# Experts' routing weights through chip memory and DMA instead of a matmul per pair, with the experts' SiLU and its weighted form in PSUM

## The chip, the cores and the metric

The kernel runs as one program on one core of a Trainium2 chip. The metric is the device time of one execution in microseconds; lower is better. TensorE is called PE below, VectorE DVE, ScalarE ACT, GpSimd POOL, and the SyncE queue that issues all transfers SP.

## The reference

One transformer block on 256 tokens of width 256: a cross attention over 4096 context rows, a self attention whose weights are a difference of two softmaxes, and a mixture of experts. Only the last part is changed. It is, cut to what matters:

```
probs  = softmax(xf @ router_w + router_b)            # 256 tokens x 64 experts
tw, ti = top_k(probs, 8);  tw = tw / sum(tw)
for e in 64 experts:                                  # hidden width 64
    h    = silu(xf @ W1[e] + B1[e]) @ W2[e] + B2[e]
    cw   = sum(where(ti == e, tw, 0))                 # the token's weight for e, mostly 0
    out += cw[:, None] * h
out += sum over 2 shared MLPs (hidden width 512) of silu(xf @ SW1 + SB1) @ SW2 + SB2
```

All 64 experts are computed for all tokens, and the weight `cw` (0 for experts that are not among a token's eight) is multiplied in.

## The kernel before, in words

The program is written by hand, engine by engine: each engine has its own list of instructions in a fixed order, and semaphores tie the lists together. Nothing is scheduled automatically. The first 420 us are the cross attention, then comes the self attention, and from about 470 us the last layer norm, the router and the mixture.

**Router.** PE multiplies the normed tokens by `rw` (L1281, L1282). DVE and ACT then make the softmax and the top eight for two tiles of 128 tokens, one after the other: `for t in range(TT)` at L925 to L934, eight small DVE steps per tile, the last of which writes `cw` (128 tokens x 64 experts). DVE splits `cw` into a rounded part and a rest (`cwcat`, L936, L937), PE transposes it (L1316), and DVE copies it out as `cwT`, 128 rows (64 experts, twice) x 256 tokens (L939).

**Units.** The mixture's hidden width is cut into 40 units of 128 rows: units 0 to 7 are the shared MLPs, units 8 to 39 the 32 pairs of experts. `hidden(u)` (L1284 to L1308) is the first product: six matmuls in float32r, since both operands are split into a high and a low part, into one of three PSUM banks (u % 3). For a pair a seventh matmul (L1308) follows: `sel`, a matrix of ones that POOL builds (L471), times `cwT` spreads the two experts' weights over their 64 rows each, into another of three PSUM banks. ACT takes the SiLU of the first product into SBUF (`sil`, L690). DVE multiplies the weight in twice, once rounded to float32r (`hidh`, L947) and once in full (`hid`, L948), and subtracts (`hidl`, L950). PE then makes the second product of the pair, called out(u) below, with `hidh`, `hidl` and the split `w2hl`: six matmuls into the accumulator `ACC` (L1340). A shared unit has no weight: its second product takes `sil` as it is.

PE's order is `hidden(0)`, `hidden(1)`, and then for every u: `hidden(u + 2)`, out(u). ACT rounds the next pair's `w2` between the SiLUs (L479 is the helper that does every copy), POOL makes its low part (L473). PE holds short rows of dummy matmuls (`idle`, L964) at the places where it waits for long.

Of the kernel before, what the change touches and what calls it, by code (L numbers as in the profile page):

```python
# [34 lines left out]
AH, AD = 16, 16  # L35
# [61 lines left out]

def build(nc, x, ctxT, wq, wk, wv, wo, awq, awk1, awk2, awv, awo, lam_in, signs_in, rw, rb, w1, b1, w2, b2, sw1, sb1, sw2, sb2, out):
    with ExitStack() as ctx:
# [28 lines left out]
        def sem(name):  # L128
            return ctx.enter_context(nc.semaphore(name))
# [47 lines left out]
        sil = take("sil", [P, FR, TOK])  # L177
        hid = take("hid", [P, FR, TOK])
        hidh = take("hidh", [P, FR, TOK], F32R)
# [11 lines left out]
        cw = take("cw", [P, TT, E])  # L191
        cwcat = take("cwcat", [P, TT, 2, E], F32R)
        cwT = take("cwT", [2 * E, TOK], F32R)
        take, again = region(16 * KB)
# [6 lines left out]
        again()  # L201
        sel = take("sel", [2 * E, E, EH], F32R)
        take, again = region(8 * KB)
# [48 lines left out]
        identr = sb("identr", [P, P], F32R)  # L252
        sel1 = sb("sel1", [2 * E, E])
        lam_row = sb("lam_row", [1, AH])
# [13 lines left out]
        b1_sb = sb("b1_sb", [P, PAIRS])  # L268
        b2_sb = sb("b2_sb", [2 * E, D])
        sb1_sb = sb("sb1_sb", [P, SHT])  # L270
# [39 lines left out]

        w1_hi, w1_split, x_high, x_split, r_psum, rmax_ready, rexp_ready, cw_ready, cw_split, cwT_psum, cwT_ready = (sem(n) for n in ("w1_hi", "w1_split", "x_high", "x_split", "r_psum", "rmax_ready", "rexp_ready", "cw_ready", "cw_split", "cwT_psum", "cwT_ready"))
        w2_hi, w2_split, hid_hi = sem("w2_hi"), sem("w2_split"), sem("hid_hi")
        sel_ready, vs_zero, rdenT_ready = sem("sel_ready"), sem("vs_zero"), sem("rdenT_ready")
        h_psum, h_act, cw_psum, h_scaled, ffn_out, f_psum, res_ready = (sem(n) for n in ("h_psum", "h_act", "cw_psum", "h_scaled", "ffn_out", "f_psum", "res_ready"))
        vstep = sem("vstep")
        SMALL = 8

# [12 lines left out]
        def _(sp):  # L330
# [15 lines left out]
            sp.dma_start(b1_sb[:], b1).then_inc(small_in, 16)  # L346
            for part in range(2):
                sp.dma_start(b2_sb[part * E:part * E + E, :], b2).then_inc(small_in, 16)
            sp.dma_start(sb1_sb[:], sb1).then_inc(small_in, 16)
# [22 lines left out]
        def _(pool):  # L372
# [14 lines left out]
            nc.gpsimd.tensor_copy(identr[:], ident[:]).then_inc(const_ready, 1)  # L387
            nc.gpsimd.tensor_tensor(sel1[:], ident[:, 0:E], ident[:, E:2 * E], op=ALU.add).then_inc(const_ready, 1)

# [87 lines left out]
        def _(act):  # L477
# [204 lines left out]
            for u in range(UNITS):  # L682
                act.wait_ge(h_psum, u + 1)
                if u >= FR:
                    if u - FR < SHT:
                        act.wait_ge(ffn_out, u - FR + 1)
                    else:
                        act.wait_ge(h_scaled, u - FR - SHT + 1)
                bias = sb1_sb[:, u:u + 1] if u < SHT else b1_sb[:, u - SHT:u - SHT + 1]
                nc.scalar.activation(sil[:, u % FR, :], (S[0][:, 0, 0:TOK], S[0][:, 1, 0:TOK], S[1][:, 0, 0:TOK])[u % FR], ACT.Silu, bias=bias).then_inc(h_act, 1)  # L690
# [7 lines left out]
        def _(dve):  # L698
            steps = [0]

            def step(ins):

                steps[0] += 1
                ins.then_inc(vstep, 1)
                dve.wait_ge(vstep, steps[0])
# [219 lines left out]
            for t in range(TT):  # L925
# [8 lines left out]
                nc.vector.tensor_scalar(cw[:, t, :], kept[:, t, :], r8[:, t:t + 1], None, ALU.mult).then_inc(cw_ready, 1)  # L934
            dve.wait_ge(cw_ready, TT)
            step(nc.vector.tensor_copy(cwcat[:, :, 0, :], cw[:]))  # L936
            nc.vector.tensor_tensor(cwcat[:, :, 1, :], cw[:], cwcat[:, :, 0, :].bitcast(F32), op=ALU.subtract).then_inc(cw_split, 1)  # L937
            dve.wait_ge(cwT_psum, 1)
            nc.vector.tensor_copy(cwT[:], MX[:, 1, 0:TOK]).then_inc(cwT_ready, 1)  # L939
            for p in range(PAIRS):  # L940
                u = SHT + p
                dve.wait_ge(cw_psum, p + 1)
                dve.wait_ge(h_act, u + 1)
                if p >= FR:
                    dve.wait_ge(ffn_out, u - FR + 1)
                spread = (S[1][:, 1, 0:TOK], MX[:, 0, 0:TOK], MX[:, 1, 0:TOK])[p % FR]
# [10 lines left out]
        def _(pe):  # L957
# [16 lines left out]
            xnT_banks = [MX[:, c, 0:TOK] for c in range(CT)]  # L974
            pe.wait_ge(const_ready, 7)
            transposed(xn, xnT_banks, xn_ready, TT, xnT_psum)
# [307 lines left out]
            def hidden(u):  # L1284
# [108 lines left out]
```

## Time and profile before

| | |
|---|---|
| median of 3 runs | 547.6 us (546.82 to 547.85) |
| profiled execution, its own time | 548.93 us |
| its span (first to last instruction) | 547.1 us |
| mean granted PE clock | 0.968 of full speed |
| PE busy | 513.9 us (94%) |
| DVE busy | 343.5 us (63%) |
| ACT busy | 289.8 us (53%) |
| POOL busy | 326.1 us (60%) |

The span is what the profiler saw of the core; the execution's own time has 1.8 us around it. Busy times are sums over all instructions of an engine; which engine sets the time in a stretch is read from the stretch. Matmuls overlap in the records, so the time that one costs in a closed row of them is the distance from one start to the next, not its own duration. The granted clock is given in parts of 2.4 GHz: 1.00 is 2.4 GHz, 0.50 is 1.2 GHz.

### The profile page before, as it was taken

Reading aid. Unit: us, or ns where it says so; the run is one execution under the profiler, and the core shown is the slowest. Engines: PE = TensorE matmul, PEld = TensorE weight load, DVE = VectorE, ACT = ScalarE, POOL = GpSimd, SP = SyncE. Lnnn points to the kernel's source line nnn. Section 1 sums busy time; section 2 is a strip of 40 time slices with the busy share of each in tenths; the row PEclk is TensorE's granted clock in tenths of the full one; section 3 lists DMA queues with packets and bytes.
Section 4 is the critical chain, followed back from the end, with each engine's and each line's share of the span. In section 5 each row is a group of like instructions: output and inputs, shape, how many; then the busy total and the mean of one; then the engine's idle time right before and its main releaser. Section 6 shows DMA issues by size and latency. Waiting matters only on the chain.

```text
span 547.1 us, 7073 instructions
## 1 busy us (share of the span) xinstructions
PE 513.9 (94%) x2587; PEld 328.0 (60%) x2587; DVE 343.5 (63%) x511; ACT 289.8 (53%) x497; POOL 326.1 (60%) x217
## 2 busy tenths in 40 slices
PE   4999999999999999999999999999997787899997
PEld 3778775455445455445455455556476544799996
DVE  3388884666755777754777741533345997337885
ACT  2867735434367645357855355445537885134542
POOL 2433526877777998878998878676769200112441
PEclk9999999999999999999999999999999575999999
DMA  6222002000000000000000452000191000000000
GB/s 211 78 77 78 1 1 93 1 0 2 0 0 1 2 0 0 2 0 1 1 2 0 155 202 104 1 0 2 39 366 58 1 1 1 1 1 1 2 2 19
DMA packets 11642, 20.59 MB, mean 38 GB/s; under 512 B 1110, under 2 KB 7896, under 8 KB 11224
## 3 DMA queue, kind: packets, MB, share of 16 engines
q1 hardware_dynamic: 11608, 20.15, 10.7%
q8 instruction: 20, 0.33, 0.2%
q14 instruction: 14, 0.11, 0.1%
HBM read 19.88 MB, written 0.26 MB: 37 GB/s over the span
## 4 chain that ended last, share of the span: by engine, by line
PE 78%; DVE 10%; ACT 5%; DMA 4%; issue 1%; SPq 1%; POOL 0%; DVEq 0%; ACTq 0%
PE ACC L1121 19%; PE S L1110 11%; PE S L1111 11%; PE MX L1014 6%; PE ACC L1340 5%; PE S L1296 5%; PE MX L1029 4%; PE S L1052 4%; DVE mpart L759 4%; PE S L1064 3%; DMA sw_sb<-sw_dram 2%; PE S L983 2%; ACT ex L646 2%; DMA wq_sb<-wq_dram 1%; PE MX L1252 1%
## 5 line engine op out<-in xcount | busy, mean ns | idle before, releaser
L417 POOL TENSOR_TENSOR sum_p<-sum_p,probs 128x512 f32<-128x512 f32 (+1 forms) x124 | 220.4, 1777 | 55.5 <-ACT probs L570 39.9
L570 ACT ACTIVATE probs<-S 128x1024 f32<-128x1024 f32 x128 | 126.2, 1026 | 130.9 <-PE S L1111 127.3
L759 DVE TENSOR_REDUCE mpart<-MX 128x2 f32<-128x1024 f32 x112 | 137.0, 1223 | 74.6 <-PE MX L1014 45.2
L1121 PE MATMUL ACC<-probs,V 128*64 128x512 f32 x512 | 123.5, 604 | 0.0
L1110 PE MATMUL S<-Q,K 128*128 128x512 f32 x256 | 103.9, 406 | 3.0 <-ACT Q L479 2.5
L1111 PE MATMUL S<-Q,K 65*128 65x512 f32 x256 | 101.4, 396 | 0.0
L804 DVE TENSOR_TENSOR ACC<-ACC,probs 128x512 f32<-128x512 f32 x65 | 45.2, 696 | 37.1 <-ACT probs L570 37.0
L1110 PEld LDWEIGHTS S<-Q,K 128*128 128x128 f32 x256 | 48.4, 189 | 27.1 <-issue 5.7
L1121 PEld LDWEIGHTS ACC<-probs,V 128*64 128x64 f32 x512 | 31.2, 136 | 54.0 <-issue 41.8
L1111 PEld LDWEIGHTS S<-Q,K 65*128 65x128 f32 x256 | 48.6, 190 | 9.1
L473 POOL TENSOR_TENSOR w2hl<-w_sb,w2hl 128x256 fp32r<-128x256 f32 x32 | 23.5, 740 | 37.3 <-ACT w2hl L479 37.3
L399 POOL TENSOR_TENSOR cl<-raw,ch 128x1024 fp32r<-128x1024 f32 x8 | 19.1, 2390 | 40.7 <-ACT ch L479 40.7
L1014 PE MATMUL MX<-K,Q 128*128 128x512 f32 x102 | 35.6, 431 | 1.9 <-DVE mpart L759 1.9
L1014 PEld LDWEIGHTS MX<-K,Q 128*128 128x128 f32 x102 | 16.7, 188 | 25.1 <-DVE mpart L759 21.9
L394 POOL TENSOR_TENSOR rstd<-var_eps,minus_half 128x2 f32<-128x2 f32 x3 | 2.1, 702 | 49.5 <-DVE var_eps L722 49.5
L1029 PE MATMUL MX<-K,Q 64*128 64x512 f32 x122 | 30.5, 495 | 0.2 <-ACT Q L479 0.2
L1029 PEld LDWEIGHTS MX<-K,Q 64*128 64x128 f32 x122 | 11.4, 183 | 31.5 <-DVE mpart L759 23.0
L690 ACT ACTIVATE sil<-S,b_sb 128x256 f32<-128x256 f32 x32 | 15.2, 475 | 27.9 <-PE S L1296 27.9
L1340 PE MATMUL ACC<-w2hl,hidh 128*128 128x256 f32 x128 | 24.4, 284 | 0.4 <-DVE hidl L950 0.4
L479 ACT ACTIVATE K<-kraw 64x512 fp32r<-64x512 f32 x38 | 23.7, 625 | 0.7
L1238 PE MATMUL MX<-ident,at 128*128 128x128 f32 x48 | 12.8, 397 | 8.8 <-DVE at L899 6.2
L452 POOL TENSOR_TENSOR w1l<-w_sb,w1h 128x1024 fp32r<-128x1024 f32 x8 | 18.6, 2366 | 3.0 <-ACT w1h L479 3.0
(217 smaller groups left out, 899.4 us busy)
## 6 DMA issues: line engine op xcount, KB each, us to landing
w_sb<-w_dram SPq DMA_DIRECT2D x2, 4096.0 KB, 13.8
raw<-ctxT_dram SPq DMA_DIRECT2D x8, 512.0 KB, 3.6
sw_sb<-sw_dram SPq DMA_DIRECT2D x2, 1024.0 KB, 14.3
wq_sb<-wq_dram SPq DMA_DIRECT2D x1, 1024.0 KB, 7.0
wo_sb<-wo_dram SPq DMA_DIRECT2D x1, 1024.0 KB, 4.9
awk_sb<-awk_dram SPq DMA_DIRECT2D x2, 512.0 KB, 5.4
awq_sb<-awq_dram SPq DMA_DIRECT2D x1, 512.0 KB, 4.0
xs<-x_dram SPq DMA_DIRECT2D x1, 256.0 KB, 2.7
```

The source lines that it names most:

```text
L417: nc.gpsimd.tensor_tensor(total[:, cols], total[:, cols], probs[:, T % RING, cols], op=ALU.add).then_inc(psum_added, 1)
L479: return nc.scalar.activation(dst, src, ACT.Copy, scale=scale)
L570: nc.scalar.activation(probs[:, T % RING], S[T % 2].rearrange("p u q -> p (u q)"), ACT.Exp, scale=XSCALE).then_inc(probs_ready, 1)
L759: nc.vector.tensor_reduce(mpart[:, c, 2 * u:2 * u + 2], src[:], AX.X, ALU.max).then_inc(mx_reduced, 1)
L804: nc.vector.tensor_tensor(ACC[:, 1, :], ACC[:, 1, :], probs[:, T % RING, 0:CHUNK], op=ALU.add).then_inc(vsum, 1)
L1014: last = mm(MX[:, w, :], Q1[g % 2][:, q:q + P], K1[g % 2][:, c * CHUNK:(c + 1) * CHUNK], start=True, stop=True)
L1029: last = mm(dst[:, w, :], Q1[g % 2][rows, q:q + P], K[g % 2][rows, c * CHUNK:(c + 1) * CHUNK], start=True, stop=True)
L1110: mm(S[T % 2][:, half, :], K1[g % 2][:, keys], Q1[g % 2][:, cols], start=True, stop=False)
L1111: last = mm(S[T % 2][:, half, :], K2[g % 2][0:HD + 1, keys], Q2[g % 2][0:HD + 1, cols], start=False, stop=True)
L1121: last = mm(ACC[HD * b:HD * b + HD, 0, :], V[:, t, g * HD:g * HD + HD], probs[:, T % RING, b * 512:b * 512 + 512], start=(t == 0), stop=(t ...
L1296: last = mm(dst, w, a, start=(k == 0), stop=(k == len(terms) - 1))
L1340: last = mm(ACC[:, t, 0:D], a[:, t * P:t * P + P], w, start=False, stop=(u == UNITS - 1 and k == len(terms) - 1))
```

## The change

The matmul at L1308 goes, and with it `sel`, `sel1`, `cwcat` and POOL's work for them. The weights get to the experts' rows in another way. PE transposes `cw` itself (64 experts x 256 tokens), DVE copies it to SBUF, SP writes it to a scratch tensor `cw_scratch` in the chip's memory, waits for that, and reads it back 32 times: each DMA takes the rows of two experts (2 x 256 values) and writes them into 64 partitions of `spread`, so that two DMAs fill the weights of two pairs. `spread` holds 16 pairs; the second half of the DMAs waits until DVE is through with the slot. The transposes stand at `u == CW_AT` with `CW_AT = 0`; they stood at u = 4.

ACT writes the SiLU of a pair into the first half of the PSUM bank that took the spread weights before (`routed(p)[0]`), DVE writes the weighted form into the second half (`routed(p)[1]`) instead of `hid` in SBUF, and reads it from there for `hidl`. The shared units' SiLU stays in SBUF. `b2` is loaded once instead of twice, and its product has 64 rows instead of 128.

```
+SLOTS_CW = 16
+BATCHES = SLOTS_CW // 2
+CW_AT = 0
...
+        def routed(p):
+            bank = (S[1][:, 1], MX[:, 0], MX[:, 1])[p % FR]
+            return bank[:, 0:TOK], bank[:, TOK:2 * TOK]
...
+            sp.wait_ge(cwT_ready, 1)
+            sp.dma_start(cw_dram, cwT[:]).then_inc(cw_out, 16)
+            sp.wait_ge(cw_out, 16)
+            cw_v = cw_dram.rearrange("(n s e) t -> n e s t", s=2, e=2)
+            for n in range(PAIRS // 2):
+                if n >= BATCHES:
+                    sp.wait_ge(h_scaled, 2 * (n - BATCHES) + 2)
+                for e in range(2):
+                    i = n % BATCHES * 2
+                    sp.dma_start(spread[EH * e:EH * e + EH, i:i + 2, :], cw_v[n, e].unsqueeze(0).to_broadcast([EH, 2, TOK])).then_inc(spread_in[n % BATCHES], 16)
...
-                    pool.wait_ge(as_psum, 3 * AH // 2)
-                    pool.wait_ge(x_split, 1)
-                    for k in range(4):
-                        e = slice(k * E // 4, (k + 1) * E // 4)
-                        nc.gpsimd.tensor_copy(sel[:, e, :], sel1[:, e].unsqueeze(2).to_broadcast([P, E // 4, EH])).then_inc(sel_ready, 1)
...
-                nc.scalar.activation(sil[:, u % FR, :], (S[0][:, 0, 0:TOK], ...)[u % FR], ACT.Silu, bias=bias).then_inc(h_act, 1)
+                nc.scalar.activation(sil[:, u % FR, :] if u < SHT else routed(u - SHT)[0], (S[0][:, 0, 0:TOK], ...)[u % FR], ACT.Silu, bias=bias).then_inc(h_act, 1)
...
-            dve.wait_ge(cw_ready, TT)
-            step(nc.vector.tensor_copy(cwcat[:, :, 0, :], cw[:]))
-            nc.vector.tensor_tensor(cwcat[:, :, 1, :], cw[:], cwcat[:, :, 0, :].bitcast(F32), op=ALU.subtract).then_inc(cw_split, 1)
             dve.wait_ge(cwT_psum, 1)
-            nc.vector.tensor_copy(cwT[:], MX[:, 1, 0:TOK]).then_inc(cwT_ready, 1)
+            nc.vector.tensor_copy(cwT[:], MX[0:E, 1, 0:TOK]).then_inc(cwT_ready, 1)
...
-                dve.wait_ge(cw_psum, p + 1)
+                dve.wait_ge(spread_in[p // 2 % BATCHES], 32 * (p // SLOTS_CW + 1))
...
-                nc.vector.tensor_tensor(hidh[:, p % FR, :], spread, sil[:, u % FR, :], op=ALU.mult).then_inc(hid_hi, 1)
-                nc.vector.tensor_tensor(hid[:, p % FR, :], spread, sil[:, u % FR, :], op=ALU.mult).then_inc(hid_hi, 1)
+                nc.vector.tensor_tensor(hidh[:, p % FR, :], spread[:, p % SLOTS_CW, :], routed(p)[0], op=ALU.mult).then_inc(hid_hi, 1)
+                nc.vector.tensor_tensor(routed(p)[1], spread[:, p % SLOTS_CW, :], routed(p)[0], op=ALU.mult).then_inc(hid_hi, 1)
                 dve.wait_ge(hid_hi, 2 * p + 2)
-                nc.vector.tensor_tensor(hidl[:, p % FR, :], hid[:, p % FR, :], hidh[:, p % FR, :].bitcast(F32), op=ALU.subtract).then_inc(h_scaled, 1)
+                nc.vector.tensor_tensor(hidl[:, p % FR, :], routed(p)[1], hidh[:, p % FR, :].bitcast(F32), op=ALU.subtract).then_inc(h_scaled, 1)
...
-                if u >= SHT:
-                    p = u - SHT
-                    if p >= FR:
-                        pe.wait_ge(h_scaled, p - FR + 1)
-                    dst = (S[1][:, 1, 0:TOK], MX[:, 0, 0:TOK], MX[:, 1, 0:TOK])[p % FR]
...
-                    mm(dst, sel[:, 2 * p:2 * p + 2, :].rearrange("k e h -> k (e h)"), cwT[:], start=True, stop=True).then_inc(cw_psum, 1)
...
-                if u == SHT - 4:
-                    pe.wait_ge(cw_split, 1)
+                if u == CW_AT:
+                    pe.wait_ge(cw_ready, TT)
                     for t in range(TT):
-                        last = nc.tensor.transpose(MX[:, 1, t * P:t * P + P], cwcat.bitcast(F32).rearrange("p t k e -> p t (k e)")[:, t, :], ident[:])
+                        last = nc.tensor.transpose(MX[0:E, 1, t * P:t * P + P], cw[:, t, :], ident[:])
```

First place, PE from the last matmul of `hidden(1)` to the first of `hidden(3)`, at the mixture's start. S is the bank of a first product, `sw1h` and `sw1l` are the shared first weights, L1323 writes the shared bias, `[waits ...]` names semaphores. Before:

```order
L1296 MATMUL S<-xh,sw1l 128x256
L1296 MATMUL S<-xh,sw1h 128x256
L1296 MATMUL S<-xl,sw1h 128x256
L1296 MATMUL S<-xh,sw1l 128x256
L1296 MATMUL S<-xh,sw1h 128x256
L1296 MATMUL S<-xl,sw1h 128x256
L1296 MATMUL S<-xh,sw1l 128x256
L1323 MATMUL ACC<-sb_sb,ones 128x256 [waits rexp_ready]
L1323 MATMUL ACC<-sb_sb,ones 128x256
L1340 MATMUL ACC<-sw_sb,sil 128x256 [waits h_act]
L1340 MATMUL ACC<-sw_sb,sil 128x256
L1296 MATMUL S<-xh,sw1h 128x256 [waits h_act]
```

The same place of the changed kernel, where L1303 is the old L1296, L1319 the old L1323 and L1336 the old L1340:

```order
L1303 MATMUL S<-xh,sw1l 128x256
L1312 MATMUL MX<-ident,cw 64x128 [waits cw_ready]
L1312 MATMUL MX<-ident,cw 64x128
L1303 MATMUL S<-xh,sw1h 128x256
L1303 MATMUL S<-xl,sw1h 128x256
L1303 MATMUL S<-xh,sw1l 128x256
L1303 MATMUL S<-xh,sw1h 128x256
L1303 MATMUL S<-xl,sw1h 128x256
L1303 MATMUL S<-xh,sw1l 128x256
L1319 MATMUL ACC<-sb_sb,ones 128x256 [waits rexp_ready]
L1319 MATMUL ACC<-sb_sb,ones 128x256
L1336 MATMUL ACC<-sw_sb,sil 128x256 [waits h_act]
```

The two transposes, with a wait for both tiles' `cw`, now stand ahead of `hidden(2)`, the bias and out(0).

Second place, PE in one pair of the loop: `hidden(u + 2)` and the first matmul of out(u). Before:

```order
L1296 MATMUL S<-xh,w1h 128x256 [waits h_act]
L1296 MATMUL S<-xl,w1h 128x256
L1296 MATMUL S<-xh,w1l 128x256
L1296 MATMUL S<-xh,w1h 128x256
L1296 MATMUL S<-xl,w1h 128x256
L1296 MATMUL S<-xh,w1l 128x256
L1308 MATMUL S<-cwT,sel 128x256 [waits h_scaled]
L1340 MATMUL ACC<-w2hl,hidh 128x256 [waits h_scaled,w2_split]
```

And now:

```order
L1303 MATMUL S<-xh,w1h 128x256 [waits h_act]
L1303 MATMUL S<-xl,w1h 128x256
L1303 MATMUL S<-xh,w1l 128x256
L1303 MATMUL S<-xh,w1h 128x256
L1303 MATMUL S<-xl,w1h 128x256
L1303 MATMUL S<-xh,w1l 128x256
L1336 MATMUL ACC<-w2hl,hidh 128x256 [waits h_scaled,w2_split]
```

One matmul and its wait are gone; the rest of the pair's order is as it was.

## Rows read from the trace of the kernel before

**Rows 1.** The page, granted PE clock in 40 equal slices, in tenths.

```profile
PEclk9999999999999999999999999999999575999999
```

**Rows 2.** Five us of the pairs' loop: PE, PEld, DVE, ACT, POOL busy; clock; DMA.

```profile
515.00:520.00 5.00, 5.00 (x44) 5.00 (x44) 4.16 (x10) 2.55 (x7) 2.25 (x4) 1.00 0.01 2
```

**Rows 3.** One pair in the timeline: start, duration, engine, line, idle before and releaser.

```profile
515.79 0.28 PE L1308 MATMUL S<-cwT,sel 128*128 128x256 f32 x1
...
515.99 0.47 ACT L690 ACTIVATE sil<-S,b_sb 128x256 f32<-128x256 f32 x1 [0.78 <-PE S L1296]
...
516.55 0.42 DVE L947 TENSOR_TENSOR hidh<-S,sil 128x256 fp32r<-128x256 f32 x1 [0.25 <-ACT sil L690]
...
517.35 0.52 DVE L950 TENSOR_TENSOR hidl<-hid,hidh 128x256 fp32r<-128x256 f32 x1
517.35 0.28 PE L1308 MATMUL MX<-cwT,sel 128*128 128x256 f32 x1
```

**Rows 4.** The mixture's start in the timeline.

```profile
477.30 4.00 POOL L471 CAST sel<-sel 128x1024 fp32r<-128x1024 f32 x4 [3.14 <-DVE xl L732]
...
478.30 0.15 DVE L927 RECIPROCAL prec<-psum_e 128x1 f32<-128x1 f32 x1
...
478.49 0.87 DVE L928 TENSOR_SCALAR prob<-pexp,prec 128x64 f32<-128x64 f32 x1
...
479.59 0.28 PE L1296 MATMUL S<-xh,sw1h 128*128 128x256 f32 x1
...
481.26 0.15 DVE L927 RECIPROCAL prec<-psum_e 128x1 f32<-128x1 f32 x1
481.44 0.26 DVE L928 TENSOR_SCALAR prob<-pexp,prec 128x64 f32<-128x64 f32 x1
...
482.24 0.47 PE L1296 MATMUL S<-xh,sw1h 128*128 128x256 f32 x1
...
482.97 0.25 DVE L934 TENSOR_SCALAR cw<-kept,r 128x64 f32<-128x64 f32 x1
```

**Rows 5.** Groups by shape, 490 us to the end: count, busy us, mean ns.

```profile
L950 DVE TENSOR_TENSOR hidl<-hid,hidh 128x256 fp32r<-128x256 f32 x32 | 16.1, 502 | 1.1
L690 ACT ACTIVATE sil<-S,b_sb 128x256 f32<-128x256 f32 x32 | 15.2, 475 | 27.9 <-PE S L1296 27.9
...
L947 DVE TENSOR_TENSOR hidh<-MX,sil 128x256 fp32r<-128x256 f32 x21 | 8.9, 425 | 6.7 <-ACT sil L690 6.1 <-PE ACC L1340 0.6
...
L952 DVE TENSOR_TENSOR xn<-ACC,xs 128x512 f32<-128x512 f32 x1 | 0.7, 692 | 1.1 <-PE ACC L1340 1.1
```

**Rows 6.** The page's groups: the DVE sum that reads and writes PSUM.

```profile
L804 DVE TENSOR_TENSOR ACC<-ACC,probs 128x512 f32<-128x512 f32 x65 | 45.2, 696 | 37.1 <-ACT probs L570 37.0
```

**Rows 7.** The last pair's second product in the timeline.

```profile
542.88 0.47 PE L1340 MATMUL ACC<-w2hl,hidh 128*128 128x256 f32 x2 [0.41 <-DVE hidl L950]
```

**Rows 8.** Two gaps of PE and the start of closed work, in the timeline.

```profile
163.25 0.50 PE L1110 MATMUL S<-Q,K 128*128 128x512 f32 x1 [1.32 <-ACT Q L479]
...
424.35 0.79 PE L1221 MATMUL S<-aks,aqh 32*128 32x256 f32 x2 [2.29 <-ACT ex L646]
...
437.17 0.90 PE L1238 MATMUL MX<-ident,at 128*128 128x128 f32 x3 [0.54 <-DVE at L899]
```

**Rows 9.** Two single us with a change of clock; columns as in rows 2.

```profile
423.00:424.00 1.00, 0.00 (x0) 0.00 (x0) 0.92 (x2) 1.00 (x7) 1.00 (x3) 0.92 0.00 0
...
440.00:441.00 1.00, 1.00 (x10) 0.57 (x8) 0.96 (x5) 1.00 (x5) 0.00 (x0) 0.55 0.00 0
```

**Rows 10.** DMA issues: count, KB each, median us to landing.

```profile
w_sb<-w_dram SPq DMA_DIRECT2D x2, 4096.0 KB, 13.8
...
xs<-x_dram SPq DMA_DIRECT2D x1, 256.0 KB, 2.7
...
out_dram<-xn SPq DMA_DIRECT2D x1, 256.0 KB, 2.2
```

**Rows 11.** The SP queue in the timeline: two issues of one line.

```profile
303.09 0.98 SPq L357 DMA_DIRECT2D awk_sb<-awk_dram  x2
```

More of the change, by code:

```diff
@@ L95, in reduced, with build @@
     return PAIRS_OF * g
-def build(nc, x, ctxT, wq, wk, wv, wo, awq, awk1, awk2, awv, awo, lam_in, signs_in, rw, rb, w1, b1, w2, b2, sw1, sb1, sw2, sb2, out):
+def build(nc, x, ctxT, wq, wk, wv, wo, awq, awk1, awk2, awv, awo, lam_in, signs_in, rw, rb, w1, b1, w2, b2, sw1, sb1, sw2, sb2, cw_dram, out):
     with ExitStack() as ctx:
@@ L177, in build @@
         sil = take("sil", [P, FR, TOK])
-        hid = take("hid", [P, FR, TOK])
         hidh = take("hidh", [P, FR, TOK], F32R)
@@ L191, in build @@
         cw = take("cw", [P, TT, E])
-        cwcat = take("cwcat", [P, TT, 2, E], F32R)
-        cwT = take("cwT", [2 * E, TOK], F32R)
+        cwT = take("cwT", [E, TOK])
         take, again = region(16 * KB)
@@ L201, in build @@
         again()
-        sel = take("sel", [2 * E, E, EH], F32R)
+        spread = take("spread", [P, SLOTS_CW, TOK])
         take, again = region(8 * KB)
@@ L252, in build @@
         identr = sb("identr", [P, P], F32R)
-        sel1 = sb("sel1", [2 * E, E])
         lam_row = sb("lam_row", [1, AH])
@@ L268, in build @@
         b1_sb = sb("b1_sb", [P, PAIRS])
-        b2_sb = sb("b2_sb", [2 * E, D])
+        b2_sb = sb("b2_sb", [E, D])
         sb1_sb = sb("sb1_sb", [P, SHT])
@@ L309, in build @@
         rden_ready, rdenT_psum, onT_ready = sem("rden_ready"), sem("rdenT_psum"), sem("onT_ready")
-        w1_hi, w1_split, x_high, x_split, r_psum, rmax_ready, rexp_ready, cw_ready, cw_split, cwT_psum, cwT_ready = (sem(n) for n in ("w1_hi", "w1_split", "x_high", "x_split", "r_psum", "rmax_ready", "rexp_ready", "cw_ready", "cw_split", "cwT_psum", "cwT_ready"))
+        w1_hi, w1_split, x_high, x_split, r_psum, rmax_ready, rexp_ready, cw_ready, cwT_psum, cwT_ready = (sem(n) for n in ("w1_hi", "w1_split", "x_high", "x_split", "r_psum", "rmax_ready", "rexp_ready", "cw_ready", "cwT_psum", "cwT_ready"))
         w2_hi, w2_split, hid_hi = sem("w2_hi"), sem("w2_split"), sem("hid_hi")
-        sel_ready, vs_zero, rdenT_ready = sem("sel_ready"), sem("vs_zero"), sem("rdenT_ready")
-        h_psum, h_act, cw_psum, h_scaled, ffn_out, f_psum, res_ready = (sem(n) for n in ("h_psum", "h_act", "cw_psum", "h_scaled", "ffn_out", "f_psum", "res_ready"))
+        vs_zero, rdenT_ready = sem("vs_zero"), sem("rdenT_ready")
+        cw_out, spread_in = sem("cw_out"), [sem(f"spread_in{i}") for i in range(BATCHES)]
+        h_psum, h_act, h_scaled, ffn_out, f_psum, res_ready = (sem(n) for n in ("h_psum", "h_act", "h_scaled", "ffn_out", "f_psum", "res_ready"))
         vstep = sem("vstep")
-        SMALL = 8
+        SMALL = 7
         A_BANKS = ((S[0][:, 0], S[0][:, 1], S[1][:, 0]), (S[1][:, 1], ACC[:, 0], ACC[:, 1]))
@@ L346, in _ @@
             sp.dma_start(b1_sb[:], b1).then_inc(small_in, 16)
-            for part in range(2):
-                sp.dma_start(b2_sb[part * E:part * E + E, :], b2).then_inc(small_in, 16)
+            sp.dma_start(b2_sb[:], b2).then_inc(small_in, 16)
             sp.dma_start(sb1_sb[:], sb1).then_inc(small_in, 16)
@@ L387, in _ @@
             nc.gpsimd.tensor_copy(identr[:], ident[:]).then_inc(const_ready, 1)
-            nc.gpsimd.tensor_tensor(sel1[:], ident[:, 0:E], ident[:, E:2 * E], op=ALU.add).then_inc(const_ready, 1)
             def inverse_deviation(n):
@@ L689, in _ @@
                 bias = sb1_sb[:, u:u + 1] if u < SHT else b1_sb[:, u - SHT:u - SHT + 1]
-                nc.scalar.activation(sil[:, u % FR, :], (S[0][:, 0, 0:TOK], S[0][:, 1, 0:TOK], S[1][:, 0, 0:TOK])[u % FR], ACT.Silu, bias=bias).then_inc(h_act, 1)
+                nc.scalar.activation(sil[:, u % FR, :] if u < SHT else routed(u - SHT)[0], (S[0][:, 0, 0:TOK], S[0][:, 1, 0:TOK], S[1][:, 0, 0:TOK])[u % FR], ACT.Silu, bias=bias).then_inc(h_act, 1)
                 p = u - SHT - FR + WR
@@ L974, in _ @@
             xnT_banks = [MX[:, c, 0:TOK] for c in range(CT)]
-            pe.wait_ge(const_ready, 7)
+            pe.wait_ge(const_ready, 6)
             transposed(xn, xnT_banks, xn_ready, TT, xnT_psum)
@@ L1326, in _ @@
                     for t in range(TT):
-                        mm(ACC[:, t, 0:D], cwT.bitcast(F32)[:, t * P:t * P + P], b2_sb[:], start=False, stop=False)
+                        mm(ACC[:, t, 0:D], cwT[:, t * P:t * P + P], b2_sb[:], start=False, stop=False)
                 if u < SHT:
@@ L1389 @@
     y = nc.dram_tensor("out_dram", (TOK, D), F32, kind="ExternalOutput").ap()
-    build(nc, out=y, **args)
+    cw = nc.dram_tensor("cw_scratch", (E, TOK), F32, kind="Internal").ap()
+    build(nc, cw_dram=cw, out=y, **args)
     r = run(nc, [feeds], core_ids=[0])
```

5 lines of the change are left out of this document (removed).

## The prediction

> **What bounds the kernel now.** I read the page first, for the stretch that the change touches. PE's granted clock is full everywhere but in three slices of the self attention, before the mixture [rows 1]; the mixture runs at 2.4 GHz. Then five us from the middle of the pairs' loop [rows 2]: PE is busy in all of it, DVE in 4.16 of 5, ACT in 2.55, POOL in 2.25. PE is the bound there, and DVE is the only engine near it. The timeline of one pair says what PE's time consists of [rows 3]: the spread matmul starts at 515.79 and the next one at 517.35, so a pair takes 1.56 us, and it holds thirteen matmuls of 256 columns (six of the first product, the spread, six of the second). One costs 1.56 / 13 = 0.12 us. DVE starts a pair when the SiLU is ready and had idled 0.25 us before it: it follows, it does not lead.
>
> The other place is the mixture's start [rows 4]. DVE works at the top eight of tile 0 from 478.30 to 481.26 and of tile 1 from 481.26 to 482.97 + 0.25 = 483.22. Meanwhile PE does not wait for it: `hidden(2)` starts at 479.59, and the shared bias and out(0) follow until `hidden(3)` at 482.24.
>
> **The change, part by part.**
>
> *The spread matmul goes:* 32 of 0.12 us, 3.84 us. The last of them buys nothing: at the end PE already waits 0.41 us for the last `hidl` [rows 7], and that chain hangs on the last first product, not on the spread behind it. So 31 x 0.12 = 3.7 us, if PE stays the bound at 1.44 us per pair.
>
> *Does it stay?* DVE does three operations per pair. Its busy time now is the distance from `hidh` at 516.55 to the end of `hidl` at 517.87, 1.32 us [rows 3], 0.12 us under the new period. `hidh` had one operand in PSUM and one in SBUF, and has so after. `hid` now writes PSUM; the nearest rows are an addition that reads and writes PSUM, 696 ns for 512 columns, and one of the same width that reads PSUM and writes SBUF, 692 ns [rows 6, 5]: no difference. `hidl` read two tiles of SBUF and takes 502 ns, while `hidh` with one operand in PSUM takes 425 [rows 5]; it now has that form, so I take 425, between 425 and 502. DVE comes to 1.24 us per pair (1.32 at the upper bound) and stays hidden behind PE. ACT's SiLU writes PSUM, which no row of ACT does; it takes 475 ns now [rows 5], ACT is busy half of the loop [rows 2], and only the last SiLU lies on the path. I take nothing, with 0.1 us to either side.
>
> *The transposes move from u = 4 to u = 0.* This is the dear part. PE now reaches the wait for both tiles' `cw` where `hidden(2)` started, at 479.59 [rows 4]. Nothing else can run meanwhile: behind the wait stand `hidden(2)`, the bias, out(0) and everything after. The wait ends when DVE has finished tile 1. That comes earlier than 483.22, since POOL's four casts for `sel` (477.30 to 481.30) are gone. They lie on tile 0 alone: its eight steps take 2.96 us against 1.96 for the same steps of tile 1, and `prob` at L928 takes 0.87 against 0.26 us [rows 4]. So I take tile 0 at 1.96 too: `cw` is ready at 478.30 + 2 x 1.96 = 482.22, and PE waits 482.22 - 479.59 = 2.63 us, with the semaphore 2.7. (If POOL were not the reason, 3.7.) The two transposes cost the same in both places. The work behind them took 2.65 us before, from 479.59 to 482.24, and takes that again, now behind the wait.
>
> The Trainium skill, page "SBUF — State Buffer", section "Who interferes with whom", says that GpSimd and VectorE share a port pair, and that a copy or `tensor_scalar` in a two-port mode and an operation with two SBUF inputs can be blocked by a GpSimd instruction that holds it. By that rule the casts are the reason, and the wait is 2.7; without it the bound of 3.7 would be as good.
>
> *PE's clock.* A wait of 2.6 us with nothing in it is longer than any between two matmuls that this trace has at full clock without a fall. A gap of 1.32 us at 163.25 left the clock alone [rows 8, 1]. In the gap of 2.29 us that ends at 424.35 [rows 8] the clock fell from 1.00 to 0.50: the us from 423 averages 0.92, so the fall is at 423.84 [rows 9], 1.8 us into the gap. It came back at 440.9 (that us averages 0.55 [rows 9]), after PE had worked without a gap since 437.17 [rows 8], 3.7 us. So I expect a fall in the new gap, and a rise after some 3.7 us of closed work, which the shared units are. At 1.2 GHz PE does half, so the 3.7 us cost 1.9; if the 0.8 us of gap left after the fall count towards the rise, (3.7 - 0.8) / 2 = 1.5. I take 1.5, from 1.0 to 1.9. Below stands no fall, 0; far above a low clock as long as that one in the trace, 17 us, 8.5 us lost.
>
> *The weights by DMA.* `cwT` is in SBUF at about 483.0 (transposes and a copy of `hidh`'s size behind 482.22). The write takes at most what the 256 KB of the output take, 2.2 us, then two issues of 0.49 us each [rows 11] and a landing as for `xs`, 2.7 [rows 10]: the first two pairs' weights are there at 488.9. Before, the last second product starts at 542.88 [rows 7], so the first one 31 x 1.56 us earlier, at 494.5, and DVE starts on it 1.5 us ahead of that; with the shift of 2.7, near 495.7. That cover is 6 us. If it is gone, DVE waits and PE behind it. From then on two pairs (2.88 us) use 262 KB, 91 GB/s; SP issues two DMAs in 0.98 us [rows 11], and the two loads of 4 MB ran at 4.19 MB / 13.8 us = 304 GB/s [rows 10]. SP's only later duty is the output, which waits for the last result anyway. Nothing is added for the transfers.
>
> *The rest* is off the path: `cwcat`'s two steps on DVE, POOL's `sel1`, one small DMA less.
>
> **The sum:** -3.7 (matmuls) + 2.7 (wait for `cw`) + 1.5 (clock) = +0.5 us. The profiled span of 547.1 becomes 547.6, and its execution of 548.93 becomes 549.4; that execution lies 1.3 us above the median, 547.6, which becomes **548.1 us**. A difference of 0.2%, 1.1 us, is about what a measurement of this kernel tells from none.
>
> **The rivals.**
>
> *The clock holds.* Then -3.7 + 2.7 = -1.0: 546.6 us, just at the edge of what can be told. For it: the trace has only one clean fall within a gap, and what ran before that gap was thinner work than the shared units' closed matmuls. Against: the new gap is longer.
>
> *The broadcast is slow (slower than before).* All 64 partitions of a DMA read the same two rows of 1 KB in chip memory, on 16 engines at once; no row shows such a read. 32 DMAs move 4.19 MB, and they must land between 486 and the last use, 495.7 + 30 x 1.44 = 539. Below 4.19 MB / 53 us = 79 GB/s DVE waits for the weights, and the loop runs at the transfers' pace: at 60 GB/s 70 us instead of 53, +17 us, 565 us. Against: 304 GB/s for rows of 1 KB and more, four times as much.
>
> The Trainium skill, page "SBUF — State Buffer", section "Door 1: The DMA port swizzle", speaks against pieces such as these: 64 partitions reach only 8 of 16 ports, 196 GB/s measured there, and two DMAs on the two halves hardly overlap. By it the estimate is 4.19 MB / 196 GB/s = 21 us, still less than 53; no run here shows it yet.
>
> *DVE becomes the bound.* If the operations on PSUM took 0.1 us more each (three per pair), a pair would take 1.32 + 0.3 = 1.62 us instead of 1.56 before: the 3.7 us turn into -1.9, and the time into 548.1 + 5.6 = 553.7. Against: the equal rows of 692 and 696 ns.
>
> *The wait is short.* If the chain of the top eight runs faster than tile 1's 1.96 us, or the matmuls' price is nearer to 0.14, one more us is won: 545.6 without a fall.
>
> **How the numbers follow.** Forecast (fall, 548.1; its own range 547.2 to 548.9): 0.5. Clock holds, 546.6: 0.27. Short wait: 0.07. Broadcast slow: 0.07. DVE bound, or a low clock for much longer: 0.09. The range from 545.8 to 549.6 takes in the clock that holds with 0.8 us to its low side and the forecast with 1.5 to its high side, and leaves out most of the last two cases and the far end of the short wait. Faster by over 0.2% (under 546.5): nearly half of the second case and the third, 0.2. Slower (over 548.7): the last two cases and the upper edge of the first, 0.25. Within: 0.55.
>
> **What would show it.** PE's period per pair: 1.44 us, no L1308; if DVE bounds, its idle before `hidh` is gone. One gap of PE of 2.6 us ahead of the transposes at L1312, released by DVE's `cw`; L928's two instances equal. In the us behind it a clock of 0.50 for three to four us, or 1.00 throughout. `hidl` near 425 ns. The first spread DMA landing 5 us or more before DVE's first `hidh`, and no wait of DVE for a DMA. I am wrong if PE waits for `cw` much more or less than 2.6 us, or if any engine waits for `spread`.

## The result: 551.0 us, slower by 0.55%

| | before | changed |
|---|---|---|
| median of 12 runs each, one chip | 547.73 us (545.46 to 550.84) | 550.99 us (547.48 to 553.95) |
| ratio to before, 95% interval | 1 | 1.0055 (1.003 to 1.0079) |
| profiled execution, its span | 548.93, 547.1 us | 552.64, 550.8 us |
| mean granted clock over the span | | 0.959 |

The time lies above the range that was forecast (545.8 to 549.6). The page of the changed kernel, PE's granted clock in 40 slices, shows a second dip where before had full speed [rows 1]:

```profile
PEclk9999999999999999999999999999998576969999
```

The mixture's start, PE in the timeline: the last matmul of `hidden(1)`, the gap, what stands behind it.

```profile
479.35 0.28 PE L1303 MATMUL S<-xh,sw1l 128*128 128x256 f32 x1
482.10 0.64 PE L1312 MATMUL MX<-ident,cw 128*64 128x128 f32 x2 [2.47 <-DVE cw L945]
482.39 0.56 PE L1303 MATMUL S<-xh,sw1h 128*128 128x256 f32 x1
...
483.95 2.07 PE L1319 MATMUL ACC<-sb_sb,ones 2*128 2x256 f32 x4
485.95 2.08 PE L1336 MATMUL ACC<-sw_sb,sil 128*128 128x256 f32 x4
```

PE reached the wait where it started `hidden(2)` before (479.63 against 479.59 [rows 4]) and idled 2.47 us, released by DVE's `cw`. But the work behind the gap is slow: the four bias products take 2.07 us. The stretches of the same time say why (columns as in [rows 2]; the clock is the third figure from the end):

```profile
480.00:481.00 1.00, 0.00 (x0) 0.00 (x0) 0.90 (x6) 0.85 (x3) 0.00 (x0) 1.00 0.00 0
481.00:482.00 1.00, 0.00 (x0) 0.00 (x0) 0.86 (x5) 0.00 (x0) 0.00 (x0) 0.84 0.00 0
482.00:484.00 2.00, 1.90 (x9) 1.64 (x9) 0.46 (x2) 0.00 (x0) 0.00 (x0) 0.50 0.03 8
...
488.00:490.00 2.00, 2.00 (x10) 1.82 (x9) 0.00 (x0) 0.47 (x1) 0.00 (x0) 0.50 0.76 196
490.00:491.00 1.00, 1.00 (x4) 0.82 (x3) 0.00 (x0) 0.00 (x0) 0.00 (x0) 0.50 0.73 204
491.00:492.00 1.00, 1.00 (x7) 1.00 (x6) 0.00 (x0) 0.00 (x0) 0.00 (x0) 0.54 0.68 207
492.00:493.00 1.00, 1.00 (x7) 0.90 (x6) 0.00 (x0) 0.47 (x1) 0.00 (x0) 1.00 0.61 200
```

The us from 481 averages 0.84, so the clock fell at 481.68, inside the gap. It was back at 491.92: 10.2 us at 1.2 GHz, where 3.7 were forecast.

Then the pairs, groups by shape from 500 us on (count, busy us, mean ns of one, idle before):

```profile
L484 POOL TENSOR_TENSOR w2hl<-w_sb,w2hl 128x256 fp32r<-128x256 f32 x26 | 19.3, 741 | 48.7 <-ACT w2hl L490 48.7
...
L701 ACT ACTIVATE MX<-S,b_sb 128x256 f32<-128x256 f32 x21 | 9.4, 448 | 16.4 <-PE S L1303 16.4
L957 DVE TENSOR_TENSOR hidl<-MX,hidh 128x256 fp32r<-128x256 f32 x21 | 8.9, 424 | 0.7
L955 DVE TENSOR_TENSOR MX<-spread,MX 128x256 f32<-128x256 f32 x21 | 8.9, 422 | 0.0
L954 DVE TENSOR_TENSOR hidh<-spread,MX 128x256 fp32r<-128x256 f32 x21 | 8.8, 421 | 6.2 <-ACT MX L701 6.2
```

DVE's three operations take 421 to 424 ns (`hidl` took 502 [rows 5]), and DVE waits for ACT before each pair, as before. PE's timeline over two pairs, the first matmul of each:

```profile
514.96 0.28 PE L1303 MATMUL S<-xh,w1h 128*128 128x256 f32 x1
...
516.40 0.28 PE L1303 MATMUL S<-xh,w1h 128*128 128x256 f32 x1
...
517.84 0.28 PE L1303 MATMUL S<-xh,w1h 128*128 128x256 f32 x1
```

A pair takes 1.44 us against 1.56 [rows 3]. The weights' transfers, by the page, and DVE's first use of them, in the timeline:

```profile
spread<-cw_scratch SPq DMA_DIRECT2D x32, 128.0 KB, 3.0
```

```profile
499.07 0.42 DVE L954 TENSOR_TENSOR hidh<-spread,S 128x256 fp32r<-128x256 f32 x1 [15.88 <-ACT S L701]
```

The first transfer was issued at 485.17 and landed some 3.0 us later; DVE waited for ACT, not for a transfer, here and in every later pair.

**The sum in the trace.** Both profiles reach the mixture within 0.1 us of each other (`hidden(0)` starts at 477.94 and at 478.06), so their spans differ only behind it: 550.8 - 547.1 = 3.7 us. The forecast's sum was +0.5. Of the 3.2 us between the two, 3.0 are clock: 4.5 lost, as the filled gap below shows, where 1.5 were forecast.

### The profile page after: what moved, and what is told of

Read it like the earlier page. It is cut to its first block, busy times and chain, and to the rows that moved or that the text cites. A ratio compares the mean times of both kernels' runs of the same rounds, so it can differ in the third digit from the quotient of the medians.

```text
span 550.8 us, 7029 instructions
## 1 busy us (share of the span) xinstructions
PE 514.9 (93%) x2555; PEld 327.4 (59%) x2555; DVE 339.5 (62%) x509; ACT 289.5 (53%) x497; POOL 321.4 (58%) x212
## 4 chain that ended last, share of the span: by engine, by line
PE 78%; DVE 10%; ACT 5%; DMA 4%; issue 1%; SPq 1%; POOL 0%; DVEq 0%; ACTq 0%
PE ACC L1128 19%; PE S L1117 11%; PE S L1118 10%; PE ACC L1336 6%; PE MX L1021 5%; PE S L1303 5%; PE MX L1036 4%; PE S L1059 4%; DVE mpart L770 4%; PE S L1071 3%; DMA sw_sb<-sw_dram 2%; PE S L990 2%; ACT ex L657 2%; DMA wq_sb<-wq_dram 1%; PE MX L1259 1%
## 5 line engine op out<-in xcount | busy, mean ns | idle before, releaser
L1336 PE MATMUL ACC<-w2hl,hidh 128*128 128x256 f32 x128 | 24.5, 284 | 0.5 <-DVE hidl L957 0.5
L1336 PEld LDWEIGHTS ACC<-w2hl,hidh 128*128 128x128 f32 x128 | 19.9, 192 | 0.7 <-issue 0.7
```

The lines of the kernel that those rows point to most:

```text
L1336: last = mm(ACC[:, t, 0:D], a[:, t * P:t * P + P], w, start=False, stop=(u == UNITS - 1 and k == len(terms) - 1))
```

## The experiments

They were made on three chips (first: four kernels up to the wait alone; second: the four with the same kernel again, the late transfers, the bias first and the SBUF form; third: the last four on the clock), each beside runs of the kernel before on the same chip. The low stretches of the self attention differ from one execution to the next, and so do the spans; so I also read from each trace the time from the transposes' start to the span's end, which holds the mixture alone. It is 550.8 - 482.10 = 68.7 us in the changed kernel's trace.

**Is it the place of the transposes?** Two kernels moved them, one by a single unit, one back to where they stood before.

```diff
-CW_AT = 0
+CW_AT = 1
```

> The changed kernel with one number other: the transposes of the experts' weights stand at u = 1 instead of u = 0, behind hidden(2), the bias and out(0). Theory (the wait and the clock's fall in it cost everything): PE reaches the transposes at about 482.2 us, when DVE has just written the weights, so the gap of 2.5 us is gone, the clock stays at 1.00 from 466 us to the end, and the 3.7 us of the 31 removed matmuls are won: 547.7 - 3.7 = about 544 us. Rival (the traffic of the spread DMAs, or the PSUM accesses, slow PE or DVE down): the time stays within 1.5 us of the changed kernel's 551, since both are unchanged here.

Measured: 545.02 us beside 548.21 before, ratio 0.9949 (0.9929 to 0.997). PE has no gap there, and its clock is full from 463 us on. With the gap away the change gains 2.8 us by the ratio, 3.2 by the medians, near the 3.7 of the thirty-one matmuls. In the traces, from the first matmul of `hidden(0)` to the span's end, it is 543.1 - 477.36 = 65.7 us against 547.1 - 478.06 = 69.0, so 3.3.

```diff
-CW_AT = 0
+CW_AT = 4
```

> The changed kernel with the transposes at u = 4, where they stood before. Theory: no gap at the mixture's start; but the weights leave DVE at about 487.9, and with the 5.5 us from there to the first landed spread DMA (483.2 to about 488.5 in the changed kernel) they are there at about 493.4, 1.4 us after DVE would take the first pair at 492. PE has two units of cover, so at most 1 us comes through: 544 to 545 us. If the DMAs' way had no slack at all elsewhere, the same wait would be seen again at later pairs, and the time would be over 546.

Measured: 544.72 us, ratio 0.9937 (0.9917 to 0.9957), no different from the last. Here the transfers' cover runs out. DVE in the timeline, the copy of `cwT` and the first pair:

```profile
487.60 0.42 DVE L947 COPY cwT<-MX 64x256 f32<-64x256 f32 x1 [5.41 <-PE MX L1312]
493.64 0.42 DVE L954 TENSOR_TENSOR hidh<-spread,S 128x256 fp32r<-128x256 f32 x1 [5.62 <-DMA spread<-cw_scratch]
```

From copy's end to use it is 5.6 us. The first SiLU was done at 491.92, so DVE started 1.7 us late; its first pair ended at 494.85, and PE came to it at 495.68 without a gap. That leaves 0.8 us, so by this profile the transposes can hardly stand much later; no later place was run.

**Is it the clock, and not the wait as such?** The changed kernel with spare products in the gap:

```diff
                 if u == CW_AT:
+                    idle(S[1][:, 1], 22)
                     pe.wait_ge(cw_ready, TT)
```

> The changed kernel with 22 dummy matmuls (bfloat16, 256 columns, 0.115 us each, into a bank that nothing uses then) ahead of the wait for the experts' weights, 2.5 us in all; the wait stays as long as it was. Theory (of the 4.8 us that the span is above 547.1 - 1.0, all is the clock): the clock stays at 1.00, the wait of 2.5 us remains, and the time is 547.7 - 1.0 = 546.7 us, with 0.7 to either side. Rival (the loss is the wait itself or the traffic): within 1 us of 551.

Measured: 547.21 us, ratio 0.9981 (0.997 to 0.9993), 1.0 us below the kernel before, with the clock at 1.00 throughout the mixture. This is the rival "the clock holds" made real, with its own time. From the transposes to the end it takes 545.4 - 481.18 = 64.2 us, 4.5 less than the 68.7 above: the price of the clock in that execution.

**Does the wait alone do it?** The kernel before with only the wait put in:

```diff
             for u in range(UNITS):
+                if u == 0:
+                    pe.wait_ge(cw_ready, TT)
                 if u == SHT - 4:
```

> The kernel before with one wait added: PE waits at u = 0, ahead of hidden(2), until both tiles' weights are written; everything else as before. Theory: PE has a gap of 3.6 us (479.6 to 483.2, POOL's casts still hold DVE), the clock falls in it and takes some 10 us to come back as in the changed kernel: 3.6 + 5 = 8 to 9 us above the kernel before, about 556 us. Rival (the DMA traffic keeps the clock low for so long): without that traffic the clock comes back after 4 us of closed work, 3.6 + 2 = 5.6 us, about 553.

Measured: 554.16 us, ratio 1.0121 (1.0102 to 1.014), 5.95 us more than before. PE idled 3.54 us in the profile, since POOL's casts are still there (the forecast's bound for that was 3.7), and the clock was low for only 3.4 us, from 483.78 to 487.19. So a low clock follows the wait without any of the rest of the change, but it was short in this profile. What made it 10.2 us in the changed kernel? Its transfers run in that stretch; the next kernels ask that.

**The same kernel again.**

> The changed kernel itself, unaltered, to see how long the low clock behind the gap lasts in other executions. If the stretch of 10.2 us belongs to the program (its transfers or the order of its work), the profile shows it again at about 10 us, the runs stay together, and the time is 2.8 us above the kernel before. If its length is drawn anew in each execution, this profile may show 3 to 10 us, and the runs spread over some 3.4 us (10.2 less 3.4 us low, half of it lost).

Measured: 548.98 us (547.23 to 553.17) beside 548.05, ratio 1.0027 (0.9999 to 1.0055). Its profile is of one of the shortest of these runs, 547.42 us. The gap in the timeline, then three stretches:

```profile
479.80 0.41 PE L1312 MATMUL MX<-ident,cw 128*64 128x128 f32 x2 [2.47 <-DVE cw L945]
...
480.85 1.13 PE L1319 MATMUL ACC<-sb_sb,ones 2*128 2x256 f32 x4
```

```profile
480.00:482.00 2.00, 2.00 (x13) 1.47 (x11) 0.42 (x1) 0.47 (x1) 0.00 (x0) 1.00 0.09 22
482.00:484.00 2.00, 2.00 (x6) 1.64 (x7) 0.00 (x0) 0.00 (x0) 0.00 (x0) 0.54 0.08 19
484.00:486.00 2.00, 2.00 (x10) 1.86 (x9) 0.00 (x0) 0.47 (x1) 0.00 (x0) 0.61 0.44 151
486.00:488.00 2.00, 2.00 (x15) 1.87 (x14) 0.00 (x0) 0.47 (x1) 0.00 (x0) 1.00 0.61 203
```

The gap is the same to 0.01 us, but the clock fell only at 482.1, after the bias products, and was back at 485.6, 3.4 us later, while transfers moved 151 GB/s. From the transposes to the end: 545.6 - 479.80 = 65.8 us, 1.6 more than with the gap filled. The length of the low stretch is not a property of the program.

**Do the transfers keep the clock low?**

```diff
             cw_v = cw_dram.rearrange("(n s e) t -> n e s t", s=2, e=2)
+            sp.wait_ge(h_act, 5)
```

> The changed kernel with the transfers of the weights held back until the fifth unit's SiLU, so that no transfer runs in the stretch of low clock (in the changed kernel they began at 485.2 us, inside it). Rival, transfers keep the clock low: the clock is back some 3.4 us after it fell, as with the wait alone in the kernel before, and the time falls by (10.2 - 3.4) / 2 = 3.4 us against the changed kernel. Theory, the gap alone makes the low stretch: no difference from the changed kernel beyond 1 us. The first pair's weights land before its SiLU either way.

Measured: 548.75 us, ratio 1.0028 (1.0 to 1.0056), the same as the unaltered kernel beside it (1.0027). In the profile the transfers began at 488.81, and the clock was low before, for 3.4 us; the time behind the transposes is 65.8 again. The spread is the same too (548.09 to 553.53 us beside 547.23 to 553.17), so the transfers do not show as a cause; of the longer runs none was profiled.

**What PE does around the gap.** First the bias products ahead of the wait:

```diff
             for u in range(UNITS):
+                if u == 0:
+                    pe.wait_ge(rexp_ready, TT)
+                    for t in range(TT):
+                        mm(ACC[:, t, 0:D], ones[0:2, :], sb2_sb[:], start=True, stop=False)
                 if u == CW_AT:
...
-                if u == 0:
-                    pe.wait_ge(rexp_ready, TT)
-                    for t in range(TT):
-                        mm(ACC[:, t, 0:D], ones[0:2, :], sb2_sb[:], start=True, stop=False)
```

> The changed kernel with the shared experts' bias products (2 rows deep, 1.0 us at full clock) issued ahead of the wait for the weights instead of behind it, so the gap at its place shrinks from 2.5 to about 1.5 us. If the clock still falls: 1.0 us less than the changed kernel. If it holds over the shorter gap: 1.0 + 4.8 = 5.8 us less, about 2.9 us below the kernel before. Rival, that the thin products behind the gap prolong the low clock: between the two, some 1.0 + 3.4 us less.

Measured: 547.01 us, ratio 0.9981 (0.9957 to 1.0004), 2.0 us less than the unaltered kernel beside it, of which the shorter gap is 1.0. The profile shows the clock falling all the same, at 480.87, though the gap is short; it was low for 3.4 us. PE in the timeline:

```profile
478.85 1.12 PE L1312 MATMUL ACC<-sb_sb,ones 2*128 2x256 f32 x4
481.39 0.63 PE L1316 MATMUL MX<-ident,cw 128*64 128x128 f32 x2 [1.42 <-DVE cw L945]
```

Here the clock fell in a gap of 1.42 us that follows the two-row products; in one of 1.32 us between closed matmuls it did not, in the kernel before [rows 8]. The medians cannot say how often.

The last four ran together on the third chip. The unaltered changed kernel and the filled gap as the measure:

> The changed kernel unaltered, as the measure for the three beside it on the same chip. Its low clock behind the gap lasted 10.2 us in one profile and 3.4 us in the other, 4.9 or 1.6 us lost beside -1.0 for the rest: runs between +0.6 and +3.9 us against the kernel before, the median between those.

> The changed kernel with 22 spare products on TensorE in the gap, so that the clock holds and all else stays. 1.0 us below the kernel before, as on the other chip. What the unaltered changed kernel beside it takes more is the price of the clock alone: 1.6 us if its low stretch is mostly short, 4.9 if mostly long.

Measured: 551.27 us, ratio 1.007 (1.0043 to 1.0097), and 547.00 us, ratio 0.9987 (0.997 to 1.0005), beside 547.57. The clock alone costs 551.27 - 547.00 = 4.3 us at the median. The profile of the former is again of its shortest run, 547.81 us, with 3.4 us of low clock; its other runs took 550.55 to 553.44 us. Now the bias products go two units before the pairs, and the gap stays:

```diff
                 if u == 0:
                     pe.wait_ge(rexp_ready, TT)
+                if u == SHT - 2:
                     for t in range(TT):
-                        mm(ACC[:, t, 0:D], ones[0:2, :], sb2_sb[:], start=True, stop=False)
+                        mm(ACC[:, t, 0:D], ones[0:2, :], sb2_sb[:], start=False, stop=False)
...
-                        last = mm(ACC[:, t, 0:D], a[:, t * P:t * P + P], w, start=False, stop=(u == UNITS - 1 and k == len(terms) - 1))
+                        last = mm(ACC[:, t, 0:D], a[:, t * P:t * P + P], w, start=(u == 0 and k == 0), stop=(u == UNITS - 1 and k == len(terms) - 1))
```

> The changed kernel with the two-row bias products moved from behind the gap to the unit before the last shared one, the gap itself unaltered at 2.47 us. Theory, these thin products prolong the low clock when they fall inside it (they ran wholly inside it in the one long stretch): low for about 3.4 us in every execution, time 0.6 us above the kernel before, and no run of the upper group. Rival, the length is drawn by chance: the same time and the same spread as the unaltered changed kernel.

Measured: 547.04 us, ratio 1.0002 (0.9988 to 1.0016), the same median as with the gap filled and 4.2 us less than the unaltered kernel. In the profile the gap, 2.47 us, and three stretches:

```profile
480.33 0.41 PE L1312 MATMUL MX<-ident,cw 128*64 128x128 f32 x2 [2.47 <-DVE cw L945]
```

```profile
480.00:482.00 2.00, 1.67 (x13) 1.60 (x13) 0.67 (x2) 0.47 (x1) 0.00 (x0) 1.00 0.00 0
482.00:484.00 2.00, 2.00 (x15) 1.87 (x14) 0.00 (x0) 0.47 (x1) 0.00 (x0) 1.00 0.17 41
484.00:486.00 2.00, 2.00 (x16) 1.90 (x15) 0.00 (x0) 0.47 (x1) 0.00 (x0) 1.00 0.11 36
```

The clock did not fall at all, and the time behind the transposes is 544.5 - 480.33 = 64.2 us, that of the filled gap. My theory had been too weak: I thought that the thin products prolong the low clock, but with them elsewhere the same gap left it at 2.4 GHz in this profile. All twelve runs have a mean granted clock of 0.965 or more, as the runs with the gap filled do; of the unaltered kernel's six, three have 0.959 or less. So a long low stretch is unlikely in any of the twelve; a short one is not excluded. Then the dose the other way:

```diff
                         mm(ACC[:, t, 0:D], ones[0:2, :], sb2_sb[:], start=True, stop=False)
+                    for t in range(TT):
+                        mm(S[1][:, 1, 0:D], ones[0:2, :], sb2_sb[:], start=True, stop=True)
```

> The changed kernel with the two-row products behind the gap done twice, the second set into a spare bank: 1.0 us more at full clock. Theory, thin products inside the low clock prolong it: the low stretch is the long one, 10 us, in nearly every execution, and the time 1.0 + 4.9 - 1.0 = 4.9 us above the kernel before. Rival, chance: 1.0 us (1.5 if half of it runs at the low clock) above the unaltered changed kernel, low for 3.4 us as often as there.

Measured: 550.84 us, ratio 1.0074 (1.0053 to 1.0095), 0.4 below the unaltered kernel beside it. The profile has 6.8 us of low clock, between the two lengths seen before. Neither expectation is met: no 10 us, and no 1.0 us more either. It doesn't decide what sets the length.

**What the PSUM part is worth.** The kernel with the transposes one unit later, SiLU and the weighted form in SBUF as before:

```diff
-                nc.scalar.activation(sil[:, u % FR, :] if u < SHT else routed(u - SHT)[0], (S[0]
+                nc.scalar.activation(sil[:, u % FR, :], (S[0]
...
-                nc.vector.tensor_tensor(routed(p)[1], spread[:, p % SLOTS_CW, :], routed(p)[0], op=ALU.mult).then_inc(hid_hi, 1)
+                nc.vector.tensor_tensor(hid[:, p % FR, :], spread[:, p % SLOTS_CW, :], sil[:, u % FR, :], op=ALU.mult).then_inc(hid_hi, 1)
```

(and the same operand in `hidh` and `hidl`; these lines are cut.)

> The kernel with the transposes one unit later (no gap), but SiLU and the weighted form written to SBUF again, the weights still by transfer. Each pair then has three products on VectorE with every operand in SBUF, of which the kernel before had one, at 502 ns. Theory that PSUM operands keep VectorE clear of GpSimd's casts: 3 x 502 = 1.51 us plus the hand-over against a period of 1.44, so 32 x 0.07 = 2.2 us or more above the same kernel with PSUM, ratio about 0.9949 + 0.004. Rival, the place of the tiles is worth nothing: ratio 0.995, the same as with PSUM.

Measured: 549.55 us, ratio 1.0024 (1.0 to 1.0049), against 0.9949 with PSUM on the first chip: some 4 us. In the traces, from the transposes to the end, 545.5 - 479.11 = 66.4 against 543.1 - 481.72 = 61.4 us. DVE in the timeline, and below it POOL:

```profile
513.98 0.42 DVE L958 TENSOR_TENSOR hidl<-hid,hidh 128x256 fp32r<-128x256 f32 x1
514.32 0.96 DVE L955 TENSOR_TENSOR hidh<-spread,sil 128x256 fp32r<-128x256 f32 x1
515.20 0.41 DVE L956 TENSOR_TENSOR hid<-spread,sil 128x256 f32<-128x256 f32 x1
515.65 0.88 DVE L958 TENSOR_TENSOR hidl<-hid,hidh 128x256 fp32r<-128x256 f32 x1
516.46 0.41 DVE L955 TENSOR_TENSOR hidh<-spread,sil 128x256 fp32r<-128x256 f32 x1
```

```profile
514.08 0.92 POOL L485 TENSOR_TENSOR w2hl<-w_sb,w2hl 128x256 fp32r<-128x256 f32 x1 [0.41 <-ACT w2hl L491]
515.51 0.74 POOL L485 TENSOR_TENSOR w2hl<-w_sb,w2hl 128x256 fp32r<-128x256 f32 x1 [0.52 <-ACT w2hl L491]
```

Each product takes 0.41 us, except the one that starts while POOL's subtraction runs: 0.88 to 0.96. DVE has no idle time between pairs and has become the bound. With one operand in PSUM all stay at 0.42. The Trainium skill, page "SBUF — State Buffer", section "Who interferes with whom", has this as a rule: a VectorE instruction with two SBUF inputs contends with a GpSimd instruction that reads SBUF, one with a single SBUF input does not. The trace agrees, 0.96 against 0.42 us.

## Why the prediction was wrong, point by point

- *31 x 0.12 us:* nearly. The period is 1.44 us, and without the gap the two kernels gained 2.8 to 3.5 us by ratios and medians; their intervals hold 3.7. In the traces it is 3.3 (65.7 against 69.0 us, with the transposes at u = 1 and at u = 4). Most of the missing 0.4 lies at the product of `b2`, for which the sum had no term. PE in the timeline, that product and the next `hidden`, before and with the transposes at u = 4:

```profile
493.08 1.03 PE L1327 MATMUL ACC<-b_sb,cwT 128*128 128x256 f32 x4
...
494.62 0.47 PE L1296 MATMUL S<-xh,w1h 128*128 128x256 f32 x1
```

```profile
492.94 1.13 PE L1323 MATMUL ACC<-b_sb,cwT 64*128 64x256 f32 x4
...
494.78 0.47 PE L1303 MATMUL S<-xh,w1h 128*128 128x256 f32 x1
```

From one to the other it takes 1.84 us against 1.54. That the 64 rows are the reason is not shown.

- *The wait for `cw`, 2.7:* nearly, 2.47 us. Tile 0's eight steps took 1.88 us without POOL's casts, and the two instances of `prob` 0.25 each (0.87 and 0.26 before [rows 4]). With the gap filled the sum of these two terms, -1.0, was measured as -1.0 and as -0.6 us, and in both traces as -0.7 (68.4 and 68.3 us from `hidden(0)` to the end, against 69.0).
- *DVE and ACT on PSUM at nothing:* right, 424 ns for `hidl` (425 forecast) and 448 for SiLU (475 before). But I gave only half of the reason: `hidl` had been slow for POOL's reads (in the kernel before 0.52 us beside POOL's subtraction and 0.42 in the pairs without it), and the change needs its PSUM part, since by transfers alone DVE's three products would be all in SBUF and cost 4 to 5 us.
- *The weights by DMA at nothing:* right. They moved 196 to 207 GB/s in the stretches shown, so the rival of a slow broadcast is out. The estimate from the Trainium skill, page "SBUF — State Buffer", section "Door 1: The DMA port swizzle", went by 196, and the trace is near it. But SP issued the first sixteen transfers in 10.38 us, 0.65 us each, which alone makes 202 GB/s; whether the ports or the queue's pace set the rate, no run separates.
- *The clock, "a rise after some 3.7 us of closed work, which the shared units are", and "I take 1.5, from 1.0 to 1.9":* this is the step that failed. The profiled execution was low for 10.2 us and lost 4.5. At the median the term is 4.3 us on the third chip, and also 4.3 in the result above, if the rest is -1.0 there too (550.99 - 547.73 + 1.0). On the second chip it is 1.9 by the same reckoning (548.98 - 548.05 + 1.0), and the two profiles taken again of this kernel show 3.4 us low and 1.6 lost, the size that I had. Three errors lie in it. I priced the fall as if each execution would repeat one length, and had the long stretch only as a far case. I took that length from the last work before one rise, though earlier in the same low stretch PE had worked as long with hardly a pause, and the clock did not rise. Three stretches of the kernel before (columns as in [rows 2]; the third is the one that I used):

```profile
427.60:431.60 4.00, 4.00 (x17) 2.64 (x17) 3.90 (x11) 2.16 (x8) 0.00 (x0) 0.50 0.00 0
432.40:436.60 4.20, 4.13 (x17) 2.59 (x17) 4.03 (x11) 3.54 (x17) 0.00 (x0) 0.50 0.00 0
437.20:440.80 3.60, 3.60 (x16) 1.97 (x18) 3.53 (x9) 2.87 (x15) 0.00 (x0) 0.50 0.02 5
```

PE was as busy in the first two as in the third; they hold eight products of 32 rows each (L1221 [rows 8]), the third none. And both low stretches of that trace lasted 17 us (423.84 to 440.9 [rows 9], and 447.74 to 464.8, where the us from 447 averages 0.87 and that from 464 averages 0.60). The third error: the shared units are not full matmuls only, since four products of two rows stand behind the gap. With either the gap filled or these products moved, the clock held in the profile and the median fell to 547.0. With the third chip's 4.3 in place of 1.5, the sum is -1.0 + 4.3 = +3.3 us; measured above were 3.3.

What stays open: why an execution gets a short low stretch or a long one (3.4, 6.8 and 10.2 us were seen), and why one chip had more of the short. One profile with the bias products moved shows a full clock; that it holds in each execution is inferred from the medians and the mean clocks. Seven profiles with the wait show a fall. In five of them it came behind the gap, 1.7 to 2.4 us after its end, while the two-row products ran or just after them. In the other two it came inside the gap: with the bias first, behind these products, and in the changed kernel's first trace before they had begun, so the gap can do it without them in front.

The best version is the change with the transposes one or four units later: 545.0 and 544.7 us, ratios 0.9949 and 0.9937, faster than both kernels.

## What to carry to other kernels

A wait put in front of TensorE costs its length and can then cost the clock behind it, so look at what stands around it: here moving the wait by one unit, filling it, or taking thin matmuls away from it each gave back the 4 us. Price a fall of the clock by several executions, not by the one trace, and test the price on every low stretch that the trace has. And where VectorE multiplies while GpSimd reads SBUF, one operand in PSUM keeps the two apart.

## What the runs showed that I had not expected

The same program, with the same gap to 0.01 us, was low for 3.4 us in one execution and 10.2 in another; behind the transposes that is 65.8 or 68.7 us, and 64.2 with the clock held. Two-row products next to a gap of 1.42 us went with a fall, while a gap of 2.47 us with closed matmuls on both sides did not. A SiLU that writes PSUM takes 448 ns, one that writes SBUF 475 [rows 5].
